# Four layer norms, two turns, four aggregations and the dense steps between attention and the hops: fourteen blocks become one

### Which function is being tuned?

```python
def _layernorm(x, axis=-1, eps=1e-05):
    m = jnp.mean(x, axis=axis, keepdims=True)
    v = jnp.var(x, axis=axis, keepdims=True)
    return (x - m) / jnp.sqrt(v + eps)

def _L1_gnn_ref(x, edge_index, Wl, bl, Wr, br):
    ...
    agg_sum = jax.ops.segment_sum(x[nbr], tgt, num_segments=n)
    ...
    agg = agg_sum / jnp.maximum(deg, 1.0)[:, None]
    out = jax.nn.relu(x @ Wl + bl + agg @ Wr + br)
    norm = jnp.linalg.norm(out, axis=1, keepdims=True) + 1e-06
    return out / norm

def _L2_gnn_ref(x, edge_index, W1, b1, W2, b2):
    ...
    for l in range(W1.shape[0]):          # three times
        agg = x + jax.ops.segment_sum(x[src], dst, num_segments=n)
        h = jnp.maximum(agg @ W1[l] + b1[l], 0.0)
        x = jnp.maximum(h @ W2[l] + b2[l], 0.0)
    return x

x = _layernorm(x + _L0_gnn_ref(x, ...))   # attention
x = _layernorm(x + _L1_gnn_ref(x, ...))
x = _layernorm(x + _L2_gnn_ref(x, ...))
x = _layernorm(x + _L3_gnn_ref(x, ...))   # three hops over the edges
```

### What does the change do?

One function, `graph_layers`, takes the place of the calls of `layer_norm`, `turn`, `aggregate`, `mean_layer`, `mlp`, `add_to_x` and `relation_parts` between attention and the hops, and of the block that loads `qw` and `kw`. It is one block: each engine runs one program from the first norm to the third, and semaphores order the work. The node table goes to HBM only after the third norm. The aggregations take their weights straight from SBUF (`k.x` or `y`), the counts have four buffers whose loads run on through all four aggregations, the norms are split 16 tiles to VectorE and 9 to ScalarE, the bias of the mean layer is a matmul of one row, and the loads for weights and hop tables are issued early. `layer_norm` stays for the last norm.

```diff
@@ build
-        layer_norm(nc, k, "norm0", table=d.nodes)
 ...
-            turn(nc, k, k.x, xT, "turn_1")
-            aggregate(nc, d, k, d.nodes, d.cntT, aggT, "agg1")
-            mean_layer(nc, p, k, xT, aggT)
-            layer_norm(nc, k, "norm1", table=d.nodes)
-
-            turn(nc, k, k.x, xT, "turn_2")
-            for layer in range(3):
-                aggregate(nc, d, k, d.nodes, d.cnt, aggT, f"agg2{layer}", add=xT)
-                mlp(nc, p, k, layer, aggT, xT, y, d.nodes if layer < 2 else None)
-            add_to_x(nc, k, y, "add2")
-            layer_norm(nc, k, "norm2", table=d.nodes)
 ...
-            relation_parts(nc, p, d, k, rel_hi_mid, rel_lo)
 ...
+            graph_layers(nc, p, d, k, xT, aggT, y, rel_hi_mid, rel_lo, qw, kw)
@@ sync engine
+                def load(t, b, kk):
+                    if a or used(kk):
+                        sp.wait_ge(summed, (t + (a * W - CB + 1)) * G)
+                    sp.dma_start(cnt[buffer(a, b)][:, :],
+                                 (d.cnt if a else d.cntT)[bass.ds(t, 1), :, 0:N].rearrange("s p f -> p (s f)")).then_inc(in_[buffer(a, b)], 16)
 ...
+            ring(sp, W, CB, loads(0))
 ...
+            ring(sp, W, CB, loads(1))
 ...
+            ring(sp, W, CB, loads(2))
+            ring(sp, W, CB, loads(3))
+            sp.wait_ge(norm_dve, 3)
+            sp.dma_start(d.nodes[0:DW, :, :].rearrange("w p f -> p w f"), x3[:, 0:DW, :]).then_inc(stored, 16)
+            sp.wait_ge(norm_act, 3 * AW)
+            sp.dma_start(d.nodes[DW:W, :, :].rearrange("w p f -> p w f"), x3[:, DW:W, :]).then_inc(stored, 16)
@@ tensor engine
+            def aggregate(a, nodes):
+                for t in range(W):
+                    b, first, last = buffer(a, t % CB), t == 0, t == W - 1
+                    pe.wait_ge(in_[b], loaded(a, t % CB, t // CB))
+                    for c, at in enumerate(chunks):
+                        if first and a < 2:
+                            pe.wait_ge(cols_ready, a * G + c + 1)
+                        nc.tensor.matmul(ps[:, c, 0:at.stop - at.start], nodes[:, t * P:(t + 1) * P], cnt[b][:, at], start=first,
+                                         stop=last, skip_group_check=True).then_inc(summed, 1)
 ...
+            for l in range(3):
+                aggregate(1 + l, y if l else k.x)
 ...
+                for c, at in enumerate(groups):
+                    pe.wait_ge(added, (1 + l) * G + c + 1)
+                    nc.tensor.matmul(ps[:, HID[c], 0:at.stop - at.start], w1[:, l, :], aggT[:, at], start=True, stop=True).then_inc(hidden_summed, 1)
+                for c, at in enumerate(groups):
+                    pe.wait_ge(hidden_ready, l * G + c + 1)
+                    nc.tensor.matmul(ps[:, OUT[c], 0:at.stop - at.start], w2[:, l, :], hT[:, at], start=True, stop=True).then_inc(out_summed, 1)
+                for g in range(G):
+                    pe.wait_ge(out_ready, l * G + g + 1)
+                    for w in range(4 * g, min(4 * g + 4, W)):
+                        mm = nc.tensor.transpose(ps[:, TURN[g], (w % 4) * P:(w % 4 + 1) * P], xT[:, w * P:(w + 1) * P], k.ident[:, :])
+                    mm.then_inc(nodes_turned, 1)
+                if l < 2:
+                    pe.wait_ge(nodes_ready, (l + 1) * G)
@@ scalar engine
+            def norm(n):
+                act.wait_ge(centred, 2 * n + 1)
 ...
+                for w in range(DW, W):
+                    nc.scalar.activation(spare[:, w - DW, :], k.x[:, w * P:(w + 1) * P], ACT.Square, accum_out=v[:, w:w + 1]).then_inc(squared, 1)
 ...
+                for w in range(DW, W):
+                    nc.scalar.activation(k.x[:, w * P:(w + 1) * P], k.x[:, w * P:(w + 1) * P], ACT.Copy, scale=v[:, w:w + 1]).then_inc(norm_act, 1)
+
+            act.wait_ge(rec_in, 16 * len(parts))
+            for a, g in parts:
+                nc.scalar.copy(field[a, g, :], rec[a, g, :, 1]).then_inc(field_ready, 1)
+            norm(0)
@@ vector engine
+            def norm(n):
+                c.link(nc.vector.tensor_reduce(s[:, :], x3, AX.X, ALU.add))
 ...
+                nc.vector.tensor_tensor(x3[:, 0:DW, :], x3[:, 0:DW, :], bc(s[:, 0:DW, None], [P, DW, D]), ALU.subtract).then_inc(centred, 1)
 ...
+            for w in range(W):
+                at = slice(w * P, (w + 1) * P)
+                c.add(nc.vector.scalar_tensor_tensor(k.x[:, at], y[:, at], length[:, w:w + 1], k.x[:, at], ALU.mult, ALU.add))
```

More of the change, by code:

```diff
@@ L1279, in _, with layer_norm @@
                     mm.then_inc(turned, 1)
-def layer_norm(nc, k, tag, table=None, out=None):
+def layer_norm(nc, k, tag, out):
     with ExitStack() as ctx:
@@ L1317, in _ @@
             sp.wait_ge(norm_ready, 1)
[L1318 to L1372, removed]
@@ L1375, in mean_layer @@
[L1375 to L1452, removed]
@@ L1516, in add_to_x @@
+            sp.dma_start(out[0:(W - 1) * P, :].rearrange("(w p) d -> p w d", p=P), x[:, 0:W - 1, :]).then_inc(stored, 16)
+            sp.dma_start(out[(W - 1) * P:N, :], x[0:TAIL, W - 1, :]).then_inc(stored, 16)
+            sp.wait_ge(stored, 32)
 def add_to_x(nc, k, y, tag, scale=1.0):
@@ L1521, in _, with graph_layers @@
             nc.vector.scalar_tensor_tensor(k.x[:, :], k.x[:, :], scale, y[:, :], ALU.mult, ALU.add)
-def relation_parts(nc, p, d, k, rel_hi_mid, rel_lo):
-    with ExitStack() as ctx:
-        m = Core(nc, ctx, "rel")
+def graph_layers(nc, p, d, k, xT, aggT, y, rel_hi_mid, rel_lo, qw, kw):
+    G = -(-W // 4)
+    CB = 4
+    DW = 16
+    AW = W - DW
+    chunks = [slice(c * 512, min((c + 1) * 512, N)) for c in range(G)]
+    groups = [slice(g * 512, min((g + 1) * 512, NP)) for g in range(G)]
+    HID = (7, 0, 1, 2, 3, 4, 5)
+    OUT = (6, 7, 0, 1, 2, 3, 4)
+    TURN = (5, 6, 7, 0, 1, 2, 3)
+    with ExitStack() as ctx:
+        m = Core(nc, ctx, "layers")
+        cnt = [m.sb(f"cnt{b}", [P, N]) for b in range(CB)]
+        hT = m.sb("hT", [P, NP])
+        sq = m.sb("sq", [P, NP])
+        spare = m.sb("spare", [P, AW, D])
+        s = m.sb("s", [P, W])
+        v = m.sb("v", [P, W])
+        length = m.sb("length", [P, W])
+        rdeg = m.sb("rdeg", [P, W])
+        wl = m.sb("wl", [D, D])
+        wr = m.sb("wr", [D, D])
+        bl = m.sb("bl", [1, D])
+        br = m.sb("br", [1, D])
+        bias = m.sb("bias", [1, 4, D])
+        w1 = m.sb("w1", [D, 3, D])
+        w2 = m.sb("w2", [D, 3, D])
+        b1 = m.sb("b1", [D, 3])
+        b2 = m.sb("b2", [D, 3])
         t = m.sb("t", [P, D])
@@ L1534, in relation_parts @@
         field = m.sb("field", [P, NBK, P])
-        field_ps = m.ps("field_ps", [P, 2, 512])
+        ps = m.ps("ps", [P, 8, 512])
+        in_ = [m.sem(f"in{b}") for b in range(CB)]
+        mean_in = m.sem("mean_in")
+        mlp_in = m.sem("mlp_in")
         rec_in = m.sem("rec_in")
+        rel_in = m.sem("rel_in")
         tables_in = m.sem("tables_in")
-        fields_ready = m.sem("fields_ready")
-        turned = m.sem("turned")
-        rel_in = m.sem("rel_in")
-        dve_step = m.sem("dve_step")
+        dve_step = m.sem("dve_step")
+        centred = m.sem("centred")
+        squared = m.sem("squared")
+        var_ready = m.sem("var_ready")
+        root_ready = m.sem("root_ready")
+        scale_ready = m.sem("scale_ready")
+        norm_dve = m.sem("norm_dve")
+        norm_act = m.sem("norm_act")
+        turned = m.sem("turned")
+        cols_ready = m.sem("cols_ready")
+        field_ready = m.sem("field_ready")
+        field_turned = m.sem("field_turned")
+        tail_ready = m.sem("tail_ready")
+        summed = m.sem("summed")
+        added = m.sem("added")
+        bias_ready = m.sem("bias_ready")
+        multiplied = m.sem("multiplied")
+        own_ready = m.sem("own_ready")
+        joined = m.sem("joined")
+        relu_ready = m.sem("relu_ready")
+        mean_squared = m.sem("mean_squared")
+        mean_summed = m.sem("mean_summed")
+        mean_root = m.sem("mean_root")
+        hidden_summed = m.sem("hidden_summed")
+        hidden_ready = m.sem("hidden_ready")
+        out_summed = m.sem("out_summed")
+        out_ready = m.sem("out_ready")
+        nodes_turned = m.sem("nodes_turned")
+        nodes_ready = m.sem("nodes_ready")
+        stored = m.sem("stored")
         block = ctx.enter_context(nc.Block())
@@ L1544, in relation_parts @@
         rest = NCK - full * P
-        chunks = d.slots[0:NCK * P, :].rearrange("(c l) f -> c (l f)", l=P)
+        slot_chunks = d.slots[0:NCK * P, :].rearrange("(c l) f -> c (l f)", l=P)
         rows = [P] * full + ([rest] if rest else [])
         parts = [(slice(0, P), slice(0, full))] + ([(slice(0, rest), slice(full, NBK))] if rest else [])
+        x3 = k.x[:, :].rearrange("p (w f) -> p w f", f=D)
+        sq3 = sq[:, :].rearrange("p (w f) -> p w f", f=D)
+        y3 = y[:, :].rearrange("p (w f) -> p w f", f=D)
@@ L1549, in _, with buffer, loaded, loads @@
+        def buffer(a, b):
+            return (a + b) % CB
+        def loaded(a, b, kk):
```

(176 more changed lines are left out.)

82 lines of the change are left out of this document (20 added, 62 removed).

### What does the profiler show before the change?

The page is one execution under the profiler, slowest core; times in us unless marked ns, Lnnn a source line. Parts: engine busy times, 40 slices in busy tenths (PEclk is TensorE's granted clock), DMA queues, the critical chain, the costliest instruction groups (busy, mean ns, idle before and its releaser), DMA issues. The chain is left out here.

```text
span 7639.2 us, 121432 instructions
## 1 busy us (share of the span) xinstructions
PE 5168.5 (68%) x27793; PEld 3295.1 (43%) x27793; DVE 4178.2 (55%) x9617; ACT 2866.3 (38%) x5568; POOL 3343.5 (44%) x3809
## 2 busy tenths in 40 slices
PE   8200006775430387866886999996999996999995
PEld 4100002223420133333443766764766664766674
DVE  9300007997559998962001655554655554655554
ACT  0000004554332486840000544443545443554443
POOL 2777771111100000000000777774777774777773
PEclk9555558998665699988998999998999998999998
DMA  0000001115933121235775666666666665666665
GB/s 17 2 2 2 2 2 61 72 75 209 410 138 115 65 70 50 69 104 188 253 254 179 138 132 133 133 132 104 136 133 132 133 132 100 137 133 132 132 132 85
DMA packets 710891, 883.51 MB, mean 116 GB/s; under 512 B 127562, under 2 KB 611648, under 8 KB 691456
## 3 DMA queue, kind: packets, MB, share of 16 engines
q1 hardware_dynamic: 575632, 588.69, 28.7%
q0 software_dynamic: 129968, 291.21, 15.4%
q10 hardware_dynamic: 5184, 2.38, 0.1%
HBM read 648.43 MB, written 340.71 MB: 129 GB/s over the span
## 5 line engine op out<-in xcount | busy, mean ns | idle before, releaser
L1736 POOL DMA_INDIRECT hop_tail_rows<-nodes,hop_tail_at x2568 | 2435.0, 948 | 3005.3 <-DVE hop_tail_at L1880 2227.0
L1921 DVE TENSOR_TENSOR hop_rt<-hop_tail_rows,hop_ps_rel 128x512 f32<-128x512 f32 x642 | 441.4, 688 | 986.8 <-DMA hop_tail_rows<-nodes,hop_tail_at 948.1
L342 POOL DMA_INDIRECT slots<-sort_rec,sort_pos_i x806 | 777.8, 965 | 377.4 <-issue 245.5
L1826 ACT COPY hop_rtT<-hop_ps_rtT 128x512 f32<-128x512 f32 x642 | 376.5, 586 | 1363.2 <-PE hop_ps_rtT L1755 1358.1
L1785 PEld LDWEIGHTS hop_ps_sum<-hop_rt,hop_exT 128*128 128x128 f32 x5136 | 678.1, 192 | 320.2 <-issue 303.7
L1798 PE MATMUL hop_ps_logit<-hop_right,hop_left 128*128 128x256 f32 x2568 | 726.0, 405 | 0.0
L1778 PE MATMUL hop_ps_right<-hop_rtT,graph_kw 128*128 128x512 f32 x1284 | 718.6, 642 | 0.7 <-ACT hop_rtT L1826 0.7
L1785 PE MATMUL hop_ps_sum<-hop_rt,hop_exT 128*128 128x129 f32 x5136 | 683.8, 276 | 6.1 <-ACT hop_exT L1831 6.1
L1266 PE MATMUL asum_ps<-asum_e_all,asum_lhs 128*99 128x416 f32 (+3 forms) x1600 | 575.0, 503 | 153.0 <-DVE asum_e_all L1229 153.0
L1838 ACT ACTIVATE hop_ex<-hop_ps_logit,hop_neg_max 128x256 f32<-128x256 f32 x1284 | 539.4, 472 | 310.3 <-DVE hop_neg_max L1910 298.8
L707 PE MATMUL count_acc<-all_zerosb 128*128 128x391 bf16 x2 | 0.8, 506 | 899.3 <-PEq L230 899.3
(11 more groups left out here) (427 smaller groups left out, 9156.4 us busy)
## 6 DMA issues: line engine op xcount, KB each, us to landing
cum<-count_cum POOLq DMA_DIRECT2D x368, 391.0 KB
agg_cnt<-cnt SPq DMA_DIRECT2D x75, 1562.5 KB, 7.4
state<-hop_state SPq DMA_DIRECT2D x642, 129.0 KB
hop_kinds<-type_rows SPq DMA_DIRECT2D x642, 128.0 KB
hop_left<-left SPq DMA_DIRECT2D x1284, 64.0 KB
hop_tail_rows<-nodes,hop_tail_at POOLq DMA_INDIRECT x2568
cntT<-split_cntT POOLq DMA_DIRECT2D x25, 1600.0 KB, 31.8
split_cum<-cum SPq DMA_DIRECT2D x25, 1564.0 KB
```

What stands on the lines that cost most here:

```text
L342: pool.indirect_dma_start(d.slots, bass.IndirectOffsetOnAxis(ap=pos_i[:, j:j + 1], axis=0), rec[:, j, :].bitcast(I32), None).then_inc(scat ...
L1736: pool.indirect_dma_start(tail_rows[b][:, j, :], None, table_rows, bass.IndirectOffsetOnAxis(ap=tail_at[b][:, j:j + 1], axis=0)).then_inc( ...
L1921: nc.vector.tensor_tensor(rt[s.slot(6)][:, :, 0:D], tail_rows[s.slot(6)][:, :, :], ps_rel[:, :].rearrange("p (j f) -> p j f", f=D), ALU.mu ...
```

### What were the times without the change?

| what | value |
|---|---|
| median of 3 runs | 7630.38 us (7630.29 to 7637.98) |
| profiled execution, its own time | 7640.86 us |
| profiled execution, span | 7639.2 us |
| first norm begins | 3364.93 us |
| first instruction of the hops on TensorE | 4178.50 us |
| TensorE busy in 3401 to 3504 (inside an aggregation) | 100.12 of 103.00 us, granted clock 0.97, DMA share 0.85, 312 GB/s |
| VectorE busy in 3560 to 3590 (mean layer's end, norm) | 28.34 of 30.00 us, TensorE 0.00 |
| last matmuls of the first aggregation to the first of the second | 3540.36 to 3621.54 us |

### What was predicted before the run?

TensorE was taken to bound the four aggregations (548.2 of 813.57 us), with five handovers on the path. These fall from 265 to 148 us, 117 us less, plus some 4 us from the clock: 7510 us, range 7492 to 7532.

### What happened to the run time?

New time over old: 0.9828, so faster.

The kernel with the change took 7501.75 us (median of 4, 7497.4 to 7504.34) against 7631.37 us for the kernel before on the same chip: ratio 0.9828, 95% interval 0.9811 to 0.9845, or 129.6 us less. The forecast was 7510 us with a range of 7492 to 7532.

What follows compares the result with a forecast made beforehand.

Steps and rivals of the forecast that it cites:

- Main cause: First norm to hops: TensorE-bound aggregations stay; the other 265 us are five handovers on the path, of which 117 us go.
- Handovers: Five stretches around the four aggregations, from 39.0, 81.2, 36.3, 36.5 and 72.5 us to 22, 54, 16, 16 and 40.
- The norm: Each norm loses about a third of its last four 3.49 us passes, taking 15.5 us instead of 18.6.
- the edge records: In the first norm ScalarE also waits for them, so with a 5 us turn the first handover becomes 22 us.
- The mean layer: In the second handover: 33 us, with more TensorE work for the bias and the bias and relu passes gone.
- the multilayer steps: Third and fourth handovers: two products of 5.54 us, transpositions of 3 us, trailing copies of 2 us; 16 us each.
- Aggregations: Four, 548.2 us, same matmuls on the same counts; some 4 us less as TensorE reaches two with its clock up.
- The way it might have ended slower: Counts or unrolled TensorE program fall behind: 1.4 us more in 100 aggregation steps, 140 us, about 7650 us; slower, chance 0.02.
- The hops: After the stage: the hops have the same code and should keep their time.

### Why was the prediction right, and where it missed?

The kernel went from 7631.4 to 7501.8 us; 7510 us was forecast with a range of 7492 to 7532.

**Main cause: right in the main, and not split up.** The gain came from transfers that stood in series between the aggregations and no longer hold TensorE up: the stores of the node table, the first counts of each aggregation and the parameters. The forecast said that the four aggregations are bound by TensorE and stay, and that the time goes from the pauses between them. Of the waits in these pauses it named four kinds (a store, a block's end, a first load, a long VectorE pass) and did not say which weighs most; the waits for parameters, 18.4 us before the change, it did not name. With all three kinds of transfer put back into the otherwise unchanged new kernel, the stage from the first norm to the hops went from 682.0 to 776.1 us, so 94.1 of the 131.6 us gained there (some 71%) were serial transfers and the low clock behind them. Put back alone, the stores were worth 37.9 us, the first counts 38.8 us and the parameters and hop tables 40.6 us; these do not add up, as each alone also queued behind loads that the new kernel asks for early (the waits for parameters were 28.2 us alone and 16.5 us with the stores and the counts put back too), or slowed the clock in a pause that another would share. The Trainium skill, "DMA: Bandwidth & Descriptors", section "Rules for kernel authors", says to issue a transfer early, compute, and wait on its semaphore late; the trace agrees, with TensorE's 66 us of waits for DMA in this stage gone.

**One block instead of fourteen: small.** The new kernel cut into 13 blocks, with all its early loads kept, took a stage of 699.0 us, 16.9 more than uncut, and with the transfers already serial the cuts added 9.6 us. The cut kernel also shows that loads can run ahead across the ends of blocks; the meetings of the engines are not what cost the time.

**Handovers: right within about 2 us each, not always for the reason given.** 22, 54, 16, 16 and 40 us were forecast, and 22.9, 52.8, 15.2, 15.2 and 37.9 us measured, 144.1 against 148 us.

- The norm was forecast at 15.5 instead of 18.6 us, "about a third of its last four passes of 3.49 us" less. A third of four such passes would be 4.7 us and give 14 us, so the figure does not follow from its reason. Measured, the second and the third norm took 15.1 us: VectorE still does the whole subtraction, in two pieces of 1.36 and 2.28 us, and only three passes shrink, to 2.29 us each.
- In the first norm the split gave nearly nothing: from its first reduction to the end of VectorE's last product it took 3382.8 - 3364.6 = 18.2 us, where the whole norm on VectorE had taken 18.6 us. ScalarE, which has 9 of the 25 tiles, could begin its squares only at 3375.9 us, 11.3 us into the norm, since it had to wait for the edge records of the hops first; then it loaded a table for 1.28 us between squares and root, and VectorE waited 2.15 and 1.28 us for it. The forecast had some 1.5 us for the edge records; against the 15.1 us of the other norms, the wait for the squares cost 2.1 us and the table load 1.0 us. In the kernel that asks for the mean layer's parameters later, so that the edge records are asked for first, ScalarE began 9.5 us into the norm, and the norm took 16.5 us.
- The mean layer was forecast at 33 us, since its bias and relu passes are gone, and took 32.4 us, where it had taken 41.9 us. The number is right and the reason is not shown: with all transfers put back and the block cut, the same new passes took 42.0 us. What they saved came only together with the early parameters and the overlap of engines, so this term owes something to luck.
- In the multilayer steps all engines followed TensorE, whose 14 + 14 matmuls and 25 transpositions take 14 us, as forecast.

**Aggregations: the step that missed.** The forecast gave 4 us, since TensorE would come "to two aggregations with its clock up". It comes to all four so (behind the turn to the first two, behind the transpositions of the multilayer step to the others), and the gain was 548.2 - 537.9 = 10.2 us. Before, even behind a turn there was a wait of 8 us for counts, and the clock was down when the aggregation began. After, nothing lies between turn and aggregation, and the turn takes the slow start. Windows of the kernel before (stretch, length, TensorE busy, granted clock, DMA share, GB/s) and of the kernel after (with the busy times of weight loads, VectorE, ScalarE and GpSimd between):

```profile
3396.00:3404.00 8.00, 0.12 (x1) 0.60 0.78 287
3404.00:3408.00 4.00, 4.00 (x5) 0.52 1.02 429
3408.00:3412.00 4.00, 4.00 (x12) 1.00 0.58 247
```

```profile
3383.00:3387.00 4.00, 4.00 (x20) 4.00 (x21) 2.49 (x4) 0.26 (x1) 0.00 (x0) 0.53 1.00 425
3387.00:3391.00 4.00, 4.00 (x16) 2.09 (x15) 3.86 (x13) 0.00 (x0) 0.00 (x0) 1.00 0.27 113
```

In the first 4 us of the first aggregation the granted clock was 0.52 (the level of 1.2 GHz) before and 1.00 (2.4 GHz) after. The run with only the first counts held, which puts the pause back, has 548.4 us for the four aggregations, as before the change. The Trainium skill, "TensorE: Matmul & The Clock Gate", section "Part 1: The HAM clock gate", says that the idle array stands at half rate and that activity releases it; by that rule the trace agrees, with 0.52 after the 8 us wait and 1.00 behind the turn. With only the stores put back, the third aggregation starts after a pause with its counts loaded and no DMA running, and its first 4 us had a granted clock of 0.63, so the slow start does not come from late counts.

**The way it might have ended slower: did not occur.** The fear was that counts or the unrolled program would fall behind by 1.4 us a step. An aggregation ran 25 steps in 134.43 us, 5.4 us each, at a DMA share of about 0.80, with no wait for counts.

**The hops: right, within what one execution can show.** From the hops to the end the profiled executions took 3460.7 us before and 3456.1 us after, and the medians moved by 129.6 us where the stage moved by 131.6. The 3456.1 us hold 5 us for clearing semaphores that stood inside the stage before; so without them the hops were some 10 us shorter. The profiled execution of the kernel before was itself 10 us above its median, and of the one after 2.6 us, so most of this is likely the spread between executions, which was not followed up.

**What stays open.** With all transfers put back and the block cut, the stage was 785.6 us against the 813.6 us of the kernel before. 22.1 of these 28 us lie in the last handover. By the traces, they are 3.5 us of the split norm, some 2 us for the addition of the last step fused with its copy out of PSUM, and 16 us between the third norm and the hops. Of these 16 us some 11 are work on the edge records and tables moved ahead of the third norm, and 4.9 are the block that clears semaphores, which moved behind the hops and was not saved. Those pieces were read off the timelines and not undone one by one. Nor was the kernel tried with the edge records kept off ScalarE in the first norm.

### What carries over to other kernels?

Look in the trace at what released the first instruction of each stage, and behind the end of a block look for a store. Where it is a load whose source was ready long ago, asking for it a stage earlier was worth its whole wait here (6.5 to 7.8 us for the first counts of each aggregation), and 1.8 to 3.0 us more for the aggregation behind it, which then does not start on a low clock. Where it is a store that is read back at once, the rows can be taken from SBUF. Measure meetings of engines before blaming them; here twelve of them with their lost overlap were worth 10 to 17 us, and the serial transfers between them 94. And look for work that only moved: a stage can gain 5 us that the rest of the program pays. Once large loads run ahead, a small transfer asked for late is dearer than it was, so the small ones have to be asked for first.

### What was not expected of the hardware?

- The parameters of a multilayer step (two 128x128 float32 weights and two biases, 129 KB) held TensorE up for 4.16 us with nothing else under way and for 7.05 to 7.09 us with loads of counts asked for ahead of them, the last one less than 1 us before; for the mean layer 4.03 us became 9.92 us. A store of 1.6 MB behind four loads of counts released TensorE after 10.4 us, at a DMA share of 0.99, where in the kernel before, with nothing ahead of it, TensorE went on 7.6 us after the store was asked for.
- Fourteen matmuls of 512 columns took 5.60 us right behind an aggregation and 7.64 to 8.43 us after a wait of 4 to 7 us for parameters. In the kernel cut into 13 blocks the third aggregation came behind a pause of 2.18 us, had a granted clock of 0.57 in its first 4 us and took 136.20 us; uncut, it came behind 1.68 us, had 1.00 and took 134.54 us.
- A table load of ScalarE moved onto the path without being touched. Before, it ran beside VectorE's first reduction and cost nothing; after, squares come first on ScalarE and the load stands between them and the root, with VectorE waiting. The timelines of ScalarE, before and after:

```profile
3364.89 1.28 ACT L1313 ACT_TABLE_LOAD   x1 [4.81 <-PEq L1144]
```

```profile
3378.62 1.28 ACT L1540 ACT_TABLE_LOAD   x1
3379.91 0.23 ACT L1540 ACTIVATE layers_v<-layers_v 128x25 f32<-128x25 f32 x1
```
